# The convolution's activation on ScalarE: a Tanh with two VectorE passes is replaced by one Silu

## The diff under test

The convolution's sum was evicted twice: once as it is (Identity, into AC), once as tanh of its half (into TX), and VectorE then made 0.5 + 0.5 TX and multiplied it into AC, for two tiles at a time. Now one Silu activation evicts the sum straight into AC. The two VectorE operations go, and with them the waits between them and ScalarE. The two drip steps that followed them for every pair of tiles become one drip step for every tile, and the generator stops at 6 places for every pair of tiles where it stopped at 7.

```diff
-                            def cvev(e, ct=ct, cvp=cvp, cvo=cvo):
+                            cv_ev[ct % 2] = st(
+                                "S", lambda e, ct=ct, cvp=cvp, cvo=cvo:
                                 e.activation(
                                     AC[:, ct * 256:(ct + 1) * 256],
-                                    cvp[:, cvo:cvo + 256], AF.Identity,
-                                    scale=1.0, bias=CB[:, ct:ct + 1])
-                                e.drain()
-                                return e.activation(
-                                    TX[:, (ct % 2) * 256:(ct % 2 + 1) * 256],
-                                    cvp[:, cvo:cvo + 256], AF.Tanh, scale=0.5,
-                                    bias=CBH[:, ct:ct + 1])
-                            cv_ev[ct % 2] = st("S", cvev, waits=[
-                                mm_cv[ct], cms.get(ct - 2)])
+                                    cvp[:, cvo:cvo + 256], AF.Silu,
+                                    scale=1.0, bias=CB[:, ct:ct + 1]),
+                                waits=[mm_cv[ct]])
+                            cm = cv_ev[ct % 2]
+                            drip(1)
                             yield
-                            if ct % 2 == 1:
-                                def comp(e, ct=ct):
-                                    e.tensor_scalar(TX[:], TX[:], 0.5, 0.5,
-                                                    ALU.mult, ALU.add)
-                                    e.drain()
-                                    return e.tensor_tensor(
-                                        AC[:, (ct - 1) * 256:(ct + 1) * 256],
-                                        AC[:, (ct - 1) * 256:(ct + 1) * 256],
-                                        TX[:], ALU.mult)
-                                cm = st("V", comp,
-                                        waits=[cv_ev[0], cv_ev[1]])
-                                cms[ct] = cms[ct - 1] = cm
-                                drip(2)
-                                yield
```

## What the kernel has to compute

```python
xn = layernorm(x)                                    # (8, 2048, 1024)
zxbcdt = einsum('bld,df->blf', xn, in_proj_w)
z, xBC, dt = split(zxbcdt, [2048, 2048 + 2304])
for k in range(4):                                   # causal convolution, 2304 channels
    y_conv = y_conv + xp[:, k:k + L, :] * conv_w[3 - k]
xBC = silu(y_conv)                                   # <- the part that the diff touches
x_part, B_part, C_part = split(xBC, [2048, 2048 + 128])
# state-space scan over tokens with dt, x_part, B_part, C_part -> y
g = (y + x_part * D) * silu(z)
attn = (g * rsqrt(mean(g ** 2) + eps) * norm_w) @ out_proj_w
# mixture of 8 experts on the same xn, all 8 computed, weighted by w_full
ffn = einsum('ne,ned->nd', w_full, einsum('nc,edc->ned', xn, expert_w))
out = x + attn + ffn
```

## Where the time went without the edit

| what | value |
|---|---|
| time, median of 2 runs | 1917.41 us (1911.3 to 1923.52) |
| time of the profiled execution | 1922.29 us |
| its span on the slowest core (core 3) | 1920.8 us |
| granted clock of the 8 cores | 0.849 to 0.877 of full speed |
| busy share: PE, PEld, DVE, ACT | 60%, 41%, 41%, 33% |
| chain that ended last: PE, DVE, ACT, issue | 46%, 12%, 12%, 8% |
| ACT L787 (Identity, 128x256) and L792 (Tanh, 128x256) | 144 each, mean 476 ns each |
| ACT L833 (Silu, 128x512) beside ACT L750 (copy, 128x512) | mean 598 ns beside 587 ns |
| ACT table loads in the whole kernel | 5, of 1.3 us; one in the middle stage (L750) |
| DVE L801 and L804 (both 128x512) | 72 each, 21.2 us and 30.6 us |

### Its profile

The page is one execution under the profiler, slowest core; times in us unless marked ns, Lnnn a source line. Parts: engine busy times, 40 slices in busy tenths (PEclk is TensorE's granted clock), DMA queues, the critical chain, the costliest instruction groups (busy, mean ns, idle before and its releaser), DMA issues.

```text
span 1920.8 us, 25905 instructions; the slowest of 8 cores (1895.5 to 1920.8 us)
## 1 busy us (share of the span) xinstructions
PE 1150.9 (60%) x7995; PEld 790.6 (41%) x7995; DVE 796.7 (41%) x1676; ACT 629.3 (33%) x1292; POOL 0.2 (0%) x4
## 2 busy tenths in 40 slices
PE   1111165777677758775867586857676868786420
PEld 1110044455445545454545353634464546454100
DVE  3643513534344424442355235432552355225325
ACT  2244135224522352135313631262135311541100
POOL 0000000000000000000000000000000000000000
PEclk9999999988898889898989997998788977677555
DMA  5852000000000100000001000010010000000079
GB/s 161 285 192 92 16 23 26 28 23 28 26 25 25 47 26 26 25 29 23 26 25 50 25 29 23 22 32 23 25 48 28 23 23 25 28 20 23 6 212 319
DMA packets 64939, 103.75 MB, mean 54 GB/s; under 512 B 8870, under 2 KB 49958, under 8 KB 62246
## 3 DMA queue, kind: packets, MB, share of 16 engines
q1 hardware_dynamic: 60198, 89.51, 14.8%
q10 hardware_dynamic: 4608, 12.58, 1.7%
HBM read 85.28 MB, written 16.78 MB: 53 GB/s over the span
## 4 chain that ended last, share of the span: by engine, by line
PE 46%; DVE 12%; ACT 12%; issue 8%; DVEq 4%; SPq 3%; ACTq 3%; DMA 0%
PE P L642 18%; ACT DGS L764 7%; PE P L1062 6%; PE P L822 6%; PE P L739 6%; PE P L775 5%; DVEq L72 3%; ACT AC L787 3%; ACTq L72 2%; DVE SCR L1009 2%; DVE Y L1004 2%; SPq L1149 2%; PE P L1044 2%; DVE Y L1015 1%; DVE S_ALL L992 1%
## 5 line engine op out<-in xcount | busy, mean ns | idle before, releaser
L642 PE MATMUL P<-EWB,XN 128*128 128x256 bf16 x4096 | 593.6, 301 | 25.1 <-DVE EWB L613 22.7
L642 PEld LDWEIGHTS P<-EWB,XN 128*128 128x128 bf16 x4096 | 439.2, 108 | 148.4 <-issue 40.5
L663 DVE SCALAR_TENSOR_TENSOR OACC<-P,WFULL,OACC 128x256 bf16<-128x256 f32 x448 | 215.3, 483 | 678.3 <-PE P L642 670.5
L775 PE MATMUL P<-XB,DGS 128*128 128x256 bf16 x576 | 101.1, 305 | 198.3 <-ACT DGS L764 197.8
L764 ACT ACTIVATE DGS<-IBF,CW 128x128 bf16<-128x128 bf16 x576 | 184.9, 392 | 16.1 <-PE P L642 2.7
L739 PE MATMUL P<-XN,WIN 128*128 128x256 bf16 x1152 | 147.3, 284 | 27.7 <-ACT XB L750 11.4
L775 PEld LDWEIGHTS P<-XB,DGS 128*128 128x128 bf16 x576 | 53.7, 106 | 238.6 <-issue 228.7
L739 PEld LDWEIGHTS P<-XN,WIN 128*128 128x128 bf16 x1152 | 114.4, 101 | 55.7 <-issue 38.0
L1062 PE MATMUL P<-WOUT,SCR 128*128 128x512 bf16 x512 | 124.4, 405 | 8.3 <-ACT SCR L1051 6.0
L787 ACT ACTIVATE AC<-P,CB 128x256 bf16<-128x256 f32 x144 | 68.6, 476 | 180.6 <-PE P L775 160.7
L822 PE MATMUL P<-WIN,XN 128*128 128x512 bf16 x512 | 124.7, 387 | 1.2 <-ACT SZ L833 0.4
(11 more groups left out here) (120 smaller groups left out, 889.1 us busy)
## 6 DMA issues: line engine op xcount, KB each, us to landing
ESTG<-we SPq DMA_DIRECT2D x256, 128.0 KB, 2.2
XR<-x SPq DMA_DIRECT2D x32, 512.0 KB, 7.4
WSTG<-wi SPq DMA_DIRECT2D x8, 1098.0 KB, 7.3
WSTG<-wi SPq DMA_DIRECT2D x8, 1078.0 KB, 8.8
WOSTG<-wo SPq DMA_DIRECT2D x16, 512.0 KB, 4.1
out<-OST ACTq DMA_DIRECT2D x16, 512.0 KB, 7.6
attd<-ATTS ACTq DMA_DIRECT2D x16, 256.0 KB, 2.0
oaccd<-OACC SPq DMA_DIRECT2D x4, 1024.0 KB, 4.4
```

Source lines behind the costliest of these rows:

```text
L642: li = e.matmul(pp4[:, of4:of4 + 256], XN[:, k * L + t * 128:k * L + (t + 1) * 128], EWB[:, eb * 2048 + k * 256:eb * 2048 + (k + 1) * 256] ...
L663: return e.scalar_tensor_tensor(OACC[:, t * 256:(t + 1) * 256], pp4[:, of4:of4 + 256], WFULL[:, t * 8 + ee:t * 8 + ee + 1], OACC[:, t * 25 ...
L775: li = e.matmul(cvp[:, cvo:cvo + 256], DGS[:, j * 128:(j + 1) * 128], XB[:, ct * XBW + 4 - dd: ct * XBW + 260 - dd], start=(dd == 0), stop ...
```

## Timing with the edit

New time over old: 0.953, so faster.

The changed kernel takes 0.953 of the time of the kernel before (95% interval 0.9479 to 0.9581), so it is about 90 us faster (0.047 of 1906 us). The medians of all executions are 1909.57 us and 1834.32 us. In some executions two or more cores run at a lower granted clock than the others, whatever the kernel, so the ratio leaves out the executions that lost most by it, and the *mean span* in the table is over the cores at the kernel's usual clock alone (48 readings before, at 0.872 or more, and 54 after, at 0.899 or more). By the mean span the change gains 99 us, which is 0.948, the lower end of the ratio's interval.

The account below looks back on a forecast made before the run. The prediction took a ScalarE-TensorE loop to pace the convolution. Removing the Tanh gave 58 us from 104 tiles and 11 us from 40, so 1917 less 69 made 1848 us, range 1815 to 1884 us.

Parts of the forecast that it names:

- The bound: Convolution: a loop between ScalarE and TensorE sets the pace, 3.54 us from one eviction to the next, TensorE idle 1.19 us.
- The term for the Tanh: Convolution loop: removing the Tanh saves 0.56 us at each of 104 waiting tiles, 58 us, plus 11 us for the others.
- The split: Convolution tiles: 104 wait for diagonals and gain 0.56 us each; 40 bound by expert matmuls or accumulations gain half, 11 us.
- One reading under the prediction: Convolution stage: 66 us for 18 tiles, 3.67 us each, with TensorE busy 40.4 us of it.
- the case of a smaller gain, 35 us: Convolution stage: a further clock fall eats part of the room the Tanh leaves, so the gain is nearer 35 us.
- the step that gave nothing to everything else: Outside the Tanh: evenly spread expert steps and VectorE's pair, 52 us lying mostly beside the path, add nothing to the sum.
- The strongest counter-case: TensorE on the chain: granted clock falls from 0.85 to 0.78, its 884 us grow by 79 us, time ends at 1927 us.

## Review

### Why the prediction was right, and where it was too small

**The bound was named rightly.** The prediction said that a loop sets the pace in the convolution: ScalarE evicts a tile, writes the next four diagonals, TensorE multiplies them, and only then the next eviction starts. After the change this loop took 2.92 us for a tile instead of 3.53 us, with little spread, and TensorE still waited 150.7 us for ScalarE's diagonals. The main cause of the gain is the Tanh that left this loop: with the Tanh alone put back into the changed kernel the time rose from 0.953 to 0.9866 of the kernel before (64 us of 90), and with the Tanh alone taken out of the kernel before it fell to 0.9637 (69 us). By the mean span of the cores that ran at their kernel's usual clock, both runs give 71 us of 99 us. That is nearly three quarters of the gain.

**The term for the Tanh was right in size.** The prediction took 0.56 us from 104 tiles and half of it from 40, and came to 69 us; the runs gave 64 to 71 us. The split was a guess that came out well. From tile to tile there are 17 steps in the first convolution and, without the first two, 15 in each of the other seven: 122, which together grew by 66.8 us on core 5 when the Tanh came back, 0.55 us each. The first two steps of a later convolution gain little (in the third, 16.10 us and 9.17 us before, 15.48 us and 9.27 us after): there TensorE finishes the chunk before, with a wait of 8.28 us for VectorE's Y (before) and 7.07 us of output projection.

One reading under the prediction was wrong. It took a stretch of 66 us on core 3 for all 18 tiles of a convolution, 3.67 us each. The stretch holds the matmuls of 17 tiles (68, four to a tile); from the third tile on the tiles stood 3.73 us apart there, and the first two steps of that convolution took 25 us. Only the case of a smaller gain, 35 us, used it.

**What fell short is the step that gave nothing to everything else.** The prediction said that the expert steps are spread more evenly and that VectorE's two passes lie mostly beside the path, and counted neither; it did not price ScalarE's second wait, which went with those passes, at all. With the Tanh back and only these three changed, the kernel was still 1.3% faster than before, about 26 us; with only the Tanh gone, 1.1% or about 20 us short of the full change. By the mean span both are 28 us. So the predicted time, 1848 us, was some 30 us above the 0.953 of 1906 us, 1816 us, which is just inside the range; two executions of the changed kernel, of 1804.61 and 1807.68 us, lie below it.

**Where those 28 us lie.** The expert steps: with the drip steps and the generator's stops alone back at their old places the mean span grew by 16 us (the ratio was 0.9575). In the profiled executions only some 3 us of that lie in the convolutions; the rest of the span grew by 12 us, and why is open. The wait: one more wait for ScalarE before each eviction, though always fulfilled, made the tile 2.99 us instead of 2.92 us, the eight convolutions 8.8 us longer and the mean span 8.9 us longer. VectorE's passes were not put back alone. The kernel with only the Tanh removed has them, the wait and the old steps, and took 12 us more than the one with the old steps alone; less 8.9 us for the wait, about 3 us are left for them. That is a difference of differences and about as large as its error, so leaving VectorE's passes uncounted was sound; leaving out the steps and the wait was not.

**The strongest counter-case went the other way.** The prediction feared that TensorE's granted clock would fall when its idle time shrinks, to 0.78, and that this would eat the gain. It rose: on core 5 from 0.874 to 0.905 over the run, and in 15 tiles of the third convolution from 0.85 to 1.00; of the eight convolutions two fell slightly (0.93 to 0.92 and 0.95 to 0.93). Before, a tile with only four matmuls on TensorE (0.60 us busy of 3.50 us) was followed by one at a granted clock of 0.50, the level of 1.2 GHz, with sixteen expert matmuls in a row. After, each tile brings TensorE some expert work. With the old steps alone put back, those 15 tiles ran at 0.93 and took 46.12 us instead of 44.44 us; that is what the clock and the uneven steps cost there together, and no run separates them. Of core 5's 97.4 us between the two profiled executions, 83.9 us lie in the eight convolutions and 13.5 us outside them. Outside, the clock was often higher too (0.87 before and 0.91 after, in the stretch between the second convolution and the third).

### What to carry to other kernels

When two engines hand a tile back and forth and each waits for the other, price every instruction in that loop, and every wait, by the number of turns: 0.55 us of ScalarE in 122 turns was worth 64 to 71 us, while ScalarE was busy only a third of the span. A list that says who ended a wait named 104 of 144 tiles here; the distance from turn to turn in the timeline shows better how many are bound.

Look also at what closes such a loop. By the kernel's text the next four diagonals wait only for the matmuls of two tiles back, not for the eviction; they stand behind it because ScalarE takes its instructions in the program's order. An order that writes them before the eviction was not tried.

When other work fills the pauses of such a loop, a turn without any, followed by a turn with two shares, can lose time (4.22 us for a turn instead of 3.53 us). But price it before moving it: here the old, uneven steps cost some 3 us in the convolutions and 12 us elsewhere, so a change of the program's order has to be measured over the whole span.

### What had not been expected of the hardware

A second wait costs time even if it has long been fulfilled: ScalarE's eviction started 0.06 us later after its matmuls (idle 1.15 us instead of 1.09 us) with a wait on a VectorE count reached before the stage began, and 144 of them made the kernel 8.9 us longer by the mean span. The profile then names a false releaser. In that kernel the group of the evictions reads as follows (columns as in the page's groups):

```profile
L788 ACT ACTIVATE AC<-P,CB 128x256 bf16<-128x256 f32 x144 | 68.6, 476 | 165.9 <-PE P L775 148.8 <-DVE OACC L663 11.5 <-DVE EWB L613 5.6
```

Nothing that the eviction waited for came from the expert accumulations or weight casts, yet they are given 11.5 and 5.6 us, presumably because VectorE counted on the same semaphore at that moment. The similar VectorE entries of the kernel before, 11.0 and 6.8 us on core 5, therefore do not show that its evictions waited for VectorE.
